# Two attentions taken in pairs of units with shared PSUM banks instead of a one-unit software pipeline

### What does this kernel compute?

```python
# layer 0: 20 heads of 64, 128 tokens, width 160, context width 256
n = layer_norm(x, ln1);  x = x + attention(n, n, a1)
n = layer_norm(x, ln2);  x = x + attention(n, context, a2)
x = geglu_ff(layer_norm(x, ln3)) + x

def attention(x, ctx, wq, wk, wv, wo, bo):
    q, k, v = x @ wq, ctx @ wk, ctx @ wv              # split into 20 heads
    attn = softmax(q @ k.T * SCALE)
    return (attn @ v) @ wo + bo
# layer 1
out = attend(q, k_text, v_text) + attend(q, k_ip, v_ip)
return out @ Wo.T + bo + hidden_states
```

### What does the change do?

Units are taken two at a time. Units of even number put queries, keys and scores into pA and pB, units of odd number into pS0 and pS1, so that a projection for unit `p + 2` waits until unit `p`'s exponentials have read the bank. The two banks pT_ and pO are shared by transposes, value products and weighted values of both units. PE now runs the scores of both units back to back, then both weighted values of the pair before, then projections, values and transposes. Probability copies go half to VectorE and half to ScalarE in both attentions (before, ScalarE did nearly all of them in the first). All chunk splitting after the first ten chunks, two of which ScalarE did, is on VectorE. GpSimd's low parts stand in groups of four (once two) behind the second unit of a pair. Value copies of a pair stand in VectorE's list before or between the reciprocals, all of them on VectorE in the late chunks. The first two pairs of the second attention have an order of their own, and the clearing of a buffer for layer 1 moves behind the last weighted values. The amount of matmul work is the same.

The diff, cut to the core (the removed loops of the engines stand in the listing above; `LOWS_BEHIND` is keyed by unit number over both attentions):

```diff
-LAG_T, LAG_O = 3, 4
-STEPS = PAIRS + LAG_O
 UNITS = 2 * PAIRS
-CTX_AT = 3
+DUOS = PAIRS // 2
 K_AHEAD = 2
-V_LATE = {(0, 1): (0, 0), (0, 2): (0, 1), (0, 4): (1, 0), (0, 5): (1, 1), (0, 7): (2, 0), (0, 8): (2, 1), (1, 8): (2, 0), (1, 9): (2, 1)}
-FILL_AT = STEPS - 2
-
-KV_AT = {PAIRS + 2: 0, PAIRS + 3: 1}
+
+
+V_LATE = {(0, 1): (1, 0), (0, 2): (1, 1), (0, 3): (2, 0), (0, 4): (2, 1), (1, 2): (2, 0), (1, 3): (2, 1)}
+
+KV_AHEAD = 2
...
-T_BY_DVE = {(0, 1, 0)} | {(1, p, 0) for p in range(PAIRS)}
-POOL_SKIPS = ((0, 6),)
-SPLIT_LATER = (2, 8)
+LOWS_BEHIND = {1: range(10, 14), 3: range(16, 18), 5: range(18, 22), 7: range(22, 26), 9: range(26, 30), 11: range(30, 34)}
...
+        duo = [(pA, pB), (pS0, pS1)]
+        pX = [pT_, pO]
+        pT_of = [[pT[:, hh, :] for hh in range(2)], [vz[:, hh * T:(hh + 1) * T] for hh in range(2)]]
+        oT_of = [oT[:, :]] * (PAIRS - 1) + [prob[:, 0, 0, :]]
...
-            later = [i for i in range(POOL_FIRST, len(CHUNKS)) if i not in DVE_LOWS]
             for a in range(2):
                 for p in range(PAIRS):
                     normalise(a * PAIRS + p)
-                    for _ in range(CHUNKS_A_STEP):
-                        if later and (a, p) not in POOL_SKIPS:
-                            low(later.pop(0))
+                    for i in LOWS_BEHIND.get(a * PAIRS + p, ()):
+                        low(i)
                     if (a, p) == (0, 6):
                         residual(0)
                     if a == 1 and 4 <= p < 4 + KC:
                         context_parts(p - 4)
-                    if (a, p) == (1, 7):
-                        pool.wait_ge(cT_full, KC)
-                        pool.memset(vz[:, :], 0.0).then_inc(vx_zero, 1)
                 if a == 0:
                     residual(1)
                     root(1)
                                    kT1[:, w * N:(w + 1) * N].unsqueeze(1).broadcast_to([P, QH, N]),
                                    head_mask.unsqueeze(2).broadcast_to([P, QH, N]), ALU.mult).then_inc(kbd_done, 1)
 
+            pool.wait_ge(o_full, UNITS)
+            pool.memset(vz[:, :], 0.0).then_inc(vx_zero, 1)
...
+                for p in range(0, PAIRS, 2):
+                    if (a, p) == (1, 0):
+                        exps(1, 0)
+                        q_copy(1, 2)
+                        q_copy(1, 3)
+                        exps(1, 1)
+                        t_copy(1, 0)
+                        exps(1, 2, [0])
+                        t_copy(1, 1)
+                        exps(1, 2, [1])
+                        continue
+                    if (a, p) != (1, 2):
+                        exps(a, p)
+                    exps(a, p + 1)
+                    if p + 2 < PAIRS:
+                        q_copy(a, p + 2)
+                    if (a, p) == (0, 0):
+                        context_high()
+                    t_copy(a, p)
+                    if p + 3 < PAIRS:
+                        q_copy(a, p + 3)
+                    elif a == 1:
+                        kv_copy(0)
+                    t_copy(a, p + 1)
+                if a == 0:
+                    for i in range(2):
+                        ahead_copy(i)
+                else:
+                    kv_copy(1)
...
+            def query(a, p):
+
                 u = a * PAIRS + p
-                pe.wait_ge(norm_done, 2 * u + hh + 1)
-                if u + hh > 0:
-                    pe.wait_ge(t_done, 2 * u + hh)
-                for b in range(B):
-                    last = nc.tensor.transpose(pT_[:, b * N:(b + 1) * N], prob[:, u % 2, hh, b * N:(b + 1) * N], ident[:, :])
-                last.then_inc(t_full, 1)
+                bank = duo[p % 2][0]
+                if (a, p) == (1, 2):
+                    bank = pX[0]
+                elif (a, p) == (1, 3):
+                    bank = pA
+                    pe.wait_ge(e_done, 2 * PAIRS + 1)
+                elif a == 1 and p < 2:
+                    pe.wait_ge(ahead_done, len(AHEAD) - 1 + p)
+                else:
+                    pe.wait_ge(e_done, 2 * (u - 2) + 1)
+                cols = slice(p * P, (p + 1) * P)
+                weights_ready(f"q{a + 1}", cols)
+                product(bank[:, :], terms(f"q{a + 1}", cols, slice(0, T), False),
+                        1 if (a, p) == (1, 0) else None).then_inc(qa_full, 1)
...
+            def p_transposes(a, p):
+
+                u = a * PAIRS + p
+                for hh in range(2):
+                    pe.wait_ge(norm_done, 2 * u + hh + 1)
+                    if p % 2:
+                        pe.wait_ge(turned[hh], u)
+                    elif (a, p) == (0, 0):
+                        pe.wait_ge(v_done, B - 1 + hh)
+                    elif (a, p) == (1, 0):
+                        pe.wait_ge((qa_done, ka_done)[hh], PAIRS + 3)
+                    elif (a, p // 2) in V_LATE:
+                        c, j = V_LATE[a, p // 2]
+                        pe.wait_ge(v_done, V_AT[a, c, 2 * j + hh] + 1)
+                    else:
+                        pe.wait_ge(o_done, u - 1 + hh)
+                    for b in range(B):
+                        last = nc.tensor.transpose(pX[hh][:, b * N:(b + 1) * N], prob[:, u % 2, hh, b * N:(b + 1) * N], ident[:, :])
+                    last.then_inc(t_full, 1)
 
             def scores(a, p):
                 u = a * PAIRS + p
-                if (a, p) == (0, 1):
-                    pe.wait_ge(q1_done, 1)
-                    pe.wait_ge(k1_done, 1)
-                else:
-                    pe.wait_ge(a_done, A_AT["q", a, p] + 1)
-                    pe.wait_ge(b_done, B_AT["k", a, p] + 1)
-                if u >= 1:
-                    pe.wait_ge(e_done, 2 * u)
+                pe.wait_ge(qa_done, u + 1)
+                pe.wait_ge(ka_done, u + 1)
+                if (a, p) == (1, 2):
+                    pe.wait_ge(qa_done, u + 2)
+                    pe.wait_ge(ka_done, u + 2)
+                elif (a, p) == (1, 3):
+                    pe.wait_ge(e_done, 2 * (u - 1))
                 for b in range(B):
                     t = slice(b * N, (b + 1) * N)
                     for hh in range(2):
                         r = slice(DH * hh, DH * hh + DH)
-                        last = mm(pS[hh][:, t], qT[r, p % 2, t], kT[r, p % 2, t], True, True)
+                        last = mm(duo[p % 2][hh][:, t], qT[r, p % 2, t], kT[r, p % 2, t], True, True)
                         if b == B - 1:
                             last.then_inc(s_full, 1)
 
...
+                for p in range(0, PAIRS, 2):
+                    if (a, p) != (1, 2):
+                        for i in range(2):
+                            scores(a, p + i)
+                    if (a, p) == (1, 0):
+                        for i in range(2, 4):
+                            query(1, i)
+                            keys(1, i)
+                        p_transposes(1, 0)
+                        for i in range(2, 4):
+                            scores(1, i)
+                        p_transposes(1, 1)
+                        continue
+                    if (a, p) == (0, 0):
+                        for b in range(B):
+                            late_values(0, 0, b)
+                        context_transposes()
+                    if p >= 2:
+                        for i in range(2):
+                            weigh(a, p - 2 + i)
+                        project(a, p - 2)
+                    if p + 2 < PAIRS:
+                        query(a, p + 2)
+                        keys(a, p + 2)
+                    elif a == 0:
+                        keys(1, 0)
+                    else:
+                        keys_values(0, 0)
+                    if (a, p // 2) in V_LATE:
+                        c, j = V_LATE[a, p // 2]
+                        for i in range(2):
+                            late_values(a, c, 2 * j + i)
+                    if p >= 2:
+                        project(a, p - 1)
+                    p_transposes(a, p)
+                    if p + 3 < PAIRS:
+                        query(a, p + 3)
+                        keys(a, p + 3)
+                    elif a == 0:
+                        keys(1, 1)
+                    else:
+                        keys_values(0, 1)
+                    p_transposes(a, p + 1)
+                if a == 0:
+                    values_ahead(0)
+                else:
+                    keys_values(1, 0)
+                for i in range(2):
+                    weigh(a, PAIRS - 2 + i)
+                if a == 0:
+                    values_ahead(1)
+                else:
+                    keys_values(1, 1)
+                for i in range(2):
+                    project(a, PAIRS - 2 + i)
...
+            to_split = iter(range(FIRST_SPLIT, len(CHUNKS)))
+
+            def split_chunks():
+                for i in itertools.islice(to_split, CHUNKS_A_STEP):
                     high(i)
-                    if i in DVE_LOWS:
-                        low(i)
+
...
+                for p in range(0, PAIRS, 2):
```

(281 more changed lines are left out.)

80 lines of the change are left out of this document (15 added, 65 removed).

### What did one profiled run look like?

One profiled execution on the slowest core, in us unless ns is written; L12 is line 12 of the kernel. 1 busy time (PEld: TensorE's weight loads), 2 busy tenths in 40 slices (PEclk: granted clock), 3 DMA queues, 4 the chain that ended last, 5 costly groups with the idle time before them and its releaser, 6 DMA issues.

```text
span 250.7 us, 5456 instructions; the slowest of 8 cores (247.9 to 250.7 us)
## 1 busy us (share of the span) xinstructions
PE 231.2 (92%) x1990; PEld 189.6 (76%) x1990; DVE 148.6 (59%) x308; ACT 141.3 (56%) x478; POOL 130.8 (52%) x146
## 2 busy tenths in 40 slices
PE   4887899999999989987999999999999998899993
PEld 2655677888888778865888888887879886678882
DVE  2962697557658965625554455454184238988913
ACT  2673766547666632557666655354345436797750
POOL 0590776657638883107833663433343999942210
PEclk9999999999999999999999999999999999999999
DMA  5689727873301202200010000000010000000000
GB/s 115 179 189 263 237 61 162 279 191 97 92 4 40 54 0 42 79 1 0 4 39 0 3 0 3 1 3 0 3 18 0 3 0 0 0 3 3 17 16 26
DMA packets 11003, 13.94 MB, mean 56 GB/s; under 512 B 993, under 2 KB 7778, under 8 KB 10978
## 3 DMA queue, kind: packets, MB, share of 16 engines
q1 hardware_dynamic: 10832, 13.53, 20.6%
q10 hardware_dynamic: 146, 0.07, 0.2%
HBM read 13.27 MB, written 0.33 MB: 54 GB/s over the span
## 4 chain that ended last, share of the span: by engine, by line
PE 70%; DVE 12%; ACT 6%; DMA 5%; issue 3%; POOL 3%; SPq 0%; DVEq 0%; POOLq 0%
PE pAB L715 29%; PE pY L715 11%; PE pO L715 10%; PE pS L715 9%; PE pT_ L793 6%; DMA staging<-in_k_rest 4%; ACT prob L556 3%; DVE nmx L1192 2%; DMA xc<-in_x 2%; PE pT_ L1014 2%; PE pY L1014 1%; DVE oT L1212 1%; DVE kT L1182 1%; DVE prob L1314 1%; DVE q_rest L1121 1%
## 5 line engine op out<-in xcount | busy, mean ns | idle before, releaser
L405 POOL TENSOR_TENSOR prob<-prob,rden 128x512 f32<-128x512 f32 x40 | 40.8, 1040 | 66.5 <-DVE rden L1201 66.3
L556 ACT ACTIVATE prob<-pS,nmx 128x128 f32<-128x128 f32 x160 | 56.2, 377 | 27.6 <-DVE nmx L1192 27.6
L1192 DVE TENSOR_REDUCE nmx<-pS 128x4 f32<-128x512 f32 x40 | 25.7, 685 | 30.6 <-PE pS L715 30.6
L547 ACT ACTIVATE pT<-pT_ 128x512 f32<-128x512 f32 x29 | 17.6, 608 | 30.9 <-PE pT_ L793 30.8
L556 ACT ACTIVATION_READ_ACCUMULATOR prob<-pS,nmx 128x1 f32 x160 | 34.7, 217 | 0.0
L793 PE MATMUL pT_<-ident,prob 128*128 128x128 f32 x160 | 24.5, 275 | 2.4 <-ACT pT L547 1.6
L715 PE MATMUL pS<-kT,qT 64*128 64x128 f32 x320 | 23.2, 284 | 1.8 <-ACT prob L556 1.3
L793 PEld LDWEIGHTS pT_<-ident,prob 128*128 128x128 f32 x160 | 19.1, 141 | 6.7 <-issue 4.1
L715 PEld LDWEIGHTS pS<-kT,qT 64*128 64x128 f32 x320 | 19.5, 187 | 6.2 <-issue 5.5
L715 PE MATMUL pO<-pT,V 128*64 128x128 f32 x320 | 21.9, 279 | 0.7 <-ACT pT L547 0.7
L1182 DVE COPY kT<-pAB 128x512 f32<-128x512 f32 x19 | 13.1, 688 | 13.6 <-PE pAB L715 13.6
(11 more groups left out here) (254 smaller groups left out, 547.6 us busy)
## 6 DMA issues: line engine op xcount, KB each, us to landing
staging<-in_k SPq DMA_DIRECT2D x5, 320.0 KB, 4.2
staging<-in_v SPq DMA_DIRECT2D x4, 320.0 KB, 9.3
staging<-in_q SPq DMA_DIRECT2D x3, 320.0 KB, 3.0
strA<-in_wo SPq DMA_DIRECT2D x1, 800.0 KB, 11.2
strB<-in_wo SPq DMA_DIRECT2D x1, 800.0 KB, 9.7
staging<-in_q_rest SPq DMA_DIRECT2D x3, 240.0 KB, 5.6
row<-in_rows SPq DMA_DIRECT2D x1, 640.0 KB, 12.0
staging<-in_w SPq DMA_DIRECT2D x2, 320.0 KB, 2.9
```

Of the source, the lines that this page charges most:

```text
L405: pool.tensor_tensor(v, v, rden[:, u % 2, hh, :].unsqueeze(2).broadcast_to([P, B, N]), ALU.mult).then_inc(norm_done, 1)
L547: nc.scalar.activation(pT[:, hh, :], pT_[:, :], ACT.Copy).then_inc(t_done, 1)
L556: last = nc.scalar.activation(prob[:, u % 2, hh, b * N:(b + 1) * N], pS[hh][:, b * N:(b + 1) * N], ACT.Exp, bias=nmx[:, u % 2, hh, b:b + 1 ...
L1192: nc.vector.tensor_reduce(nmx[:, u % 2, hh, :], pS[hh][:, :].rearrange("p (b n) -> p b n", b=B), AX.X, ALU.max, negate=True).then_inc(m_do ...
```

### What were the times without the change?

| what | value |
|---|---|
| measured times | 253.2, 268.14, 275.96 us |
| profiled execution, its own time | 252.71 us |
| its span on the slowest core (fastest core) | 250.7 us (247.9 us) |
| TensorE (PE) busy | 231.2 us, 92% |
| VectorE (DVE) busy | 148.6 us, 59% |
| ScalarE (ACT) busy | 141.3 us, 56% |
| GpSimd (POOL) busy | 130.8 us, 52% |
| chain that ended last, PE / DVE / ACT / DMA / POOL | 70 / 12 / 6 / 5 / 3% |

### What was expected?

The prediction took TensorE to bound both attentions in their steady state. It summed -2.5 (starts) - 2 (hand-over) + 1 (new waits) = -3.5 us against 252.7 us profiled, giving 249 us, range 242.5 to 257.

### What happened to the run time?

The edit saved 3.7% of the run time.

The changed kernel took 243.62 us (median of five runs; 242.78 at the lowest) against 253.2 us for the kernel before (median of five), a ratio of 0.9632 with a 95% interval of 0.9599 to 0.9665. Its profiled execution took 243.97 us, with spans of 238.5 to 242.0 us over the eight cores. (The ratio and the experiments compare runs in which all cores had nearly the same granted clock; a few others, such as the 268.14 and 275.96 us listed ahead, are left out.)

A forecast was written before the change was run, and what follows sets the result against it.

The forecast's parts named there:

- The steady state can give back only small bubbles; none into the sum.: Both attentions' steady stretches, TensorE-bound: unchanged matmul work leaves only small bubbles between kinds of work, none counted in the sum.
- The starts give back about 2.5 us, the hand-over 2 us.: TensorE's idle time: about 2.5 of 2.66 us back at both attentions' starts, perhaps 2 us at the hand-over between them.
- VectorE is a limit in the first attention; about 1 us of new waits.: First attention: VectorE densely busy in a fixed order, late key copies can hold the next scores, about 1 us of new waits.
- The 1.40 us of waits from 80 to 90 us: TensorE's idle time in that window, in the first attention, where VectorE was busy 8.55 of 10 us; most expected to stay.
- The slower outcome: VectorE limits the first attention: last four pairs each wait 2.5 us, less 3 us gained elsewhere, about 260 us; slower chance 0.20.

### Why was the prediction right in sign and wrong in size?

The main cause of the measured 3.7% is the number of edges between full-array and part-array work on TensorE. The scores use 64 rows of the array and the weighted values 64 columns. In these runs each change from full-array work to one of these, or back, costs TensorE 0.15 to 0.17 us; a change between two kinds of full-array work costs about nothing (four transposes take 0.44 us behind projections, and as long behind other transposes). Counted in TensorE's instructions from the first scores to the last value product, there are 60 such edges before and 26 after, because two units' scores now stand back to back, and so do two units' weighted values, and no value product stands between scores and weighted values any more. 34 edges fewer are 5.1 to 5.8 us of the 9.6 us. Two runs show the price: with 20 small transposes put between the paired blocks, which adds 40 edges, the changed kernel took 250.66 us, 0.9946 of the kernel before; with the same 20 transposes among full-array work it took 244.0 us. TensorE's busy time differs by 6.0 us between the two, the whole time by 6.7. The Trainium skill states in "TensorEngine Tiling (Array Packing)", section "Key Properties", that "Changing tiling mode (not just tile) drains the TensorE". The runs agree with that and add the price, 0.15 to 0.17 us per change in this kernel; what happens inside the array, no run here can show.

**"The steady state can give back only small bubbles; none into the sum."** This is the step that failed: the changes of kind of work were put at nothing, and they gave back 5.1 to 5.8 us. It read a window of 10 us with TensorE busy for 10.00 us as a window without loss. The changed kernel shows 10.00 us in the same window, 130 to 140 us, and still does 0.56 us less per pair of units for the same work. The busy time of a matmul record has a modelled end, so the small delays at edges can lie inside it. The Trainium skill says, in "Perfetto Trace Analysis", section "Tensor Engine Instruction (MATMUL, LD_WEIGHTS)", that the end of a matmul is estimated. The chain of waits, block by block, showed the loss in the kernel before already: four query matmuls took 1.13 us behind the weighted values, and such a matmul takes 0.23 us in the middle of a block. Twenty units in two attentions made the small bubbles the largest term.

**"The starts give back about 2.5 us, the hand-over 2 us."** This was too much for both. TensorE's idle time, medians over the eight cores, was 3.5 us before and 4.0 us after in the first attention, 0.7 and 0.0 us at the hand-over, 2.2 and 1.0 us in the second attention. So 1.9 us came back where 4.5 us were forecast, and the first attention lost 0.5 us. At its start a wait of 1.2 us for ScalarE's copy of turned probabilities gave way to one of 1.0 us for VectorE's. In all, waits explain 1.4 us of the gain. (On the slowest cores alone the named waits fell from 8.7 to 5.1 us, but 2.5 us of the earlier sum was waiting for late weights at the start, which differs from core to core.) Edges and waits together give 6.5 to 7.2 us; the rest, 2.4 to 3.1 us, is not told apart.

**"VectorE is a limit in the first attention; about 1 us of new waits."** The mechanism was right and the size too small. The 1.40 us of waits from 80 to 90 us that were expected to stay went: they had been waits for ScalarE's copies and one for GpSimd. The new waits are larger. VectorE's busy time rose from 148.6 to 158.0 us, with 9.23 us in the window from 60 to 70 us. TensorE now waits 2.2 us for copies of turned probabilities by VectorE, 1.3 us for a low part of a query weight, 0.7 us for a value copy and 0.5 us for a key copy, 4.7 us in all; 0.9 us of this is in the second attention. The splits of VectorE beside GpSimd's low parts are again long: one took 0.48 us, with GpSimd idle, and its like 1.84 us, while GpSimd wrote a low part from 84.64 to 86.44 us.

```profile
81.40 0.48 DVE L1210 CAST q_rest<-staging 96x640 fp32r<-96x640 f32 x1
...
84.95 1.84 DVE L1210 CAST q_rest<-staging 96x640 fp32r<-96x640 f32 x1
```

So the forecast of 249 us had the right way, but its largest term was set to zero, and 9.6 us came back where 3.5 to 4 were forecast. The time lies in the range that was given, 242.5 to 257 us; that is the width of the range and not the sum, since the terms that were counted gave 1.4 us together. Faster by over 2% had been given a chance of 0.34, less than the 0.46 for within 2%. The slower outcome it named, VectorE as the first attention's limit, did not come about because these new waits stayed below what the edges and the old waits gave back.

The four low parts behind each pair's second unit are needed for that. With two behind every unit the kernel took 247.66 us, and TensorE waited 4.2 us more for the normalising products; a fall of the granted clock on some cores is in that time too (0.57 from 44 to 48 us on the slowest). What the value copies ahead of the reciprocals are worth by themselves was not tried.

### What carries over to other kernels?

A TensorE that is busy for the whole of a window may still lose time: measure from one block to the next and over whole cycles, and compare a block behind its like with the same block behind another kind. Where some matmuls use only 64 rows or 64 columns of the array, put blocks of the same kind next to each other, and count the changes to and from the full array as a cost of their own (0.15 to 0.17 us here). Two different kinds of part-array work side by side save less: the first weighted values took 1.02 us right behind scores and the second, behind their like, 0.87. Then see who must copy what between them: moving value products ahead of the scores in the old order saved edges and cost more in a wait for a bank, so grouping needs the banks, and the lists of the other engines, to follow.

### What did the runs show of the hardware that was not expected?

A 128x128 transpose took 0.11 us among full-array work and 0.26 us between two score blocks, and it lengthened the scores behind it from 0.89 to 1.09 us. The second of two neighbouring score blocks, which writes another pair of banks and has waits of its own, had no such extra, so in this kernel neither a change of bank nor a wait that is already met makes the edge. Weighted values took 1.02 us behind scores, and as long behind a transpose, against 0.87 us behind other weighted values: going straight from 64-row to 64-column work cost about as much (0.15 us) as coming from the full array.
